# Order of DVE work in the last feed-forward block, with some products on ACT and four sums on ACT and POOL

**Profiler page.** One profiled execution on the slowest core, in us unless ns is written; L12 is line 12 of the kernel. 1 busy time (PEld: TensorE's weight loads), 2 busy tenths in 40 slices (PEclk: granted clock), 3 DMA queues, 4 the chain that ended last, 5 costly groups with the idle time before them and its releaser, 6 DMA issues.

```text
span 1723.7 us, 29795 instructions; the slowest of 8 cores (1709.8 to 1723.7 us)
## 1 busy us (share of the span) xinstructions
PE 1503.0 (87%) x11671; PEld 519.4 (30%) x11880; DVE 1122.3 (65%) x2128; ACT 1411.8 (82%) x1391; POOL 155.2 (9%) x233
## 2 busy tenths in 40 slices
PE   1469969999897999968899999999999999999974
PEld 0234423333232333312233233332322333222342
DVE  2798858887655556587288638637735745665586
ACT  1567859999999999998878998999898899899422
POOL 1101010000000000110021101001000100110001
PEclk9789989999999999969999999999999999999987
DMA  8764255553322221992545634534543442462012
GB/s 166 137 132 104 83 174 135 129 132 86 126 68 80 78 88 60 199 228 78 173 114 184 147 101 145 141 102 138 138 115 105 127 156 86 131 170 87 7 38 86
DMA packets 165047, 205.73 MB, mean 119 GB/s; under 512 B 109488, under 2 KB 118704, under 8 KB 164912
## 3 DMA queue, kind: packets, MB, share of 16 engines
q1 hardware_dynamic: 144736, 141.61, 31.6%
q0 software_dynamic: 20176, 62.20, 13.2%
HBM read 142.23 MB, written 49.28 MB: 111 GB/s over the span
## 4 chain that ended last, share of the span: by engine, by line
PE 72%; ACT 14%; DVE 5%; DMA 4%; issue 3%; SPq 0%; POOL 0%; DVEq 0%; another core or an unknown queue 0%; POOLq 0%; ACTq 0%
PE p_fil L517 27%; PE psc L893 15%; PE p_att L924 13%; ACT pt L909 9%; PE psc L517 5%; PE p_den L932 5%; DMA xn_fm<-xn_tm 2%; PE p_den L517 1%; PE p_att L517 1%; ACT w L741 1%; ACT bh L738 1%; ACT bh L701 1%; PE p_fil L771 1%; DMA s_k<-w 1%; DMA c_att<-s_att 1%
## 5 line engine op out<-in xcount | busy, mean ns | idle before, releaser
L909 ACT ACTIVATE pt<-psc 128x1024 bf16<-128x1024 f32 x1024 | 1019.8, 1030 | 138.8 <-PE psc L897 121.6
L893 PE MATMUL psc<-qsl,ksl 64*128 64x512 bf16 x1024 | 401.0, 394 | 50.8 <-ACT pt L909 35.6
L897 PE MATMUL psc<-qsl,ksl 64*128 64x512 bf16 x1024 | 402.1, 395 | 0.0
L924 PE MATMUL p_att<-pt,vsl 128*32 128x512 bf16 x4096 | 323.7, 393 | 28.5 <-ACT pt L909 21.2
L893 PEld LDWEIGHTS psc<-qsl,ksl 64*128 64x128 bf16 x1024 | 94.3, 93 | 470.7 <-issue 470.5
L932 PE MATMUL p_den<-pt,ones_bf 128*32 128x512 bf16 x2048 | 205.1, 389 | 0.0
L517 PE MATMUL p_fil<-xn_fm,w 128*128 128x512 bf16 x732 | 188.6, 390 | 5.1 <-issue 4.4
L517 PE MATMUL p_fil<-c_xk,w 128*128 128x512 bf16 (+1 forms) x433 | 114.0, 378 | 19.8 <-DVE c_xk L1239 12.6
L995 DVE CAST dsb<-p_den 128x512 bf16<-128x512 f32 x64 | 44.0, 688 | 123.3 <-PE p_den L932 123.0
L1113 POOL TENSOR_TENSOR c_sm<-c_sm,cst 128x1 f32<-128x1 f32 x96 | 65.0, 677 | 641.3 <-DVE c_sm L1111 619.6
L517 PE MATMUL p_fil<-w,c_ka 128*128 128x512 bf16 x374 | 104.4, 380 | 8.0 <-ACT pt L909 3.5
(11 more groups left out here) (182 smaller groups left out, 1880.4 us busy)
## 6 DMA issues: line engine op xcount, KB each, us to landing
ksl<-s_k SPq DMA_DIRECT2D x63, 512.0 KB, 4.6
vsl<-s_v SPq DMA_DIRECT2D x63, 512.0 KB, 5.1
xa<-x SPq DMA_DIRECT2D x32, 512.0 KB, 5.6
c_x<-x SPq DMA_DIRECT2D x32, 512.0 KB, 7.2
out<-c_x POOLq DMA_DIRECT2D x32, 512.0 KB, 3.2
s_k<-w POOLq DMA_DIRECT2D x8, 1024.0 KB, 5.4
s_v<-v_st POOLq DMA_DIRECT2D x16, 512.0 KB, 4.5
s_q<-w POOLq DMA_DIRECT2D x8, 1024.0 KB, 5.2
```

The costliest lines, as they stand in the source:

```text
L893: T(lambda t: t.matmul(reg[:, 0:512], ksl[sl][0:64, c * 128:(c + 1) * 128], qsl[sl][0:64, :], start=True, stop=True, skip_group_check=True ...
L897: tok = T(lambda t: t.matmul(reg[:, 512:1024], ksl[sl][64:128, c * 128:(c + 1) * 128], qsl[sl][64:128, :], start=True, stop=True, skip_gro ...
L909: B["exp"][g] = S(lambda s: s.activation(pt[g % NPT][:], psc[g % 2][:], AF.Exp, scale=0.125), [B["q"][g], B["pvg"].get(g - NPT, A["pt_free ...
L924: T(lambda t, c=c, g=g, k=k: t.matmul(p_att[k * 32:(k + 1) * 32, :], vsl[sl][:, c * 128 + k * 32:c * 128 + (k + 1) * 32], pt[g % NPT][:, ( ...
```

**Timings so far.**

| what | value |
|---|---|
| median time (3 runs, 1722.21 to 1722.62) | 1722.55 us |
| the profiled execution's own time | 1725.26 us |
| its span (slowest of 8 cores, which run 1709.8 to 1723.7) | 1723.7 us |
| PE busy, share of the span | 1503.0 us, 87% |
| ACT busy | 1411.8 us, 82% |
| DVE busy | 1122.3 us, 65% |
| POOL busy | 155.2 us, 9% |
| mean granted TensorE clock, by core | 0.956 to 0.963 |

**Task.**

```python
x = x + layernorm(attention(layernorm(x)))    # 16 x 2048 x 1024, 16 heads of 64
y = layernorm(x)
y_prev = y shifted by one token (zero ahead of the first)
xr = mu_r * y + (1 - mu_r) * y_prev           # per channel
xk = mu_k * y + (1 - mu_k) * y_prev
r = sigmoid(xr @ W_r.T)
k = square(relu(xk @ W_k.T))
x = x + layernorm(r * (k @ W_v.T))
```

**Patch.** In the last block, `b_norm` writes tiles 2 and 3 only when tiles 0 and 1 have issued their transposes; the slack of the tiles' DVE work goes from 0.4 (tiles 0, 1) and 0.05 (tiles 2, 3) to 1.5 and 1.0. The half mixes of that block get a slack of 3.0 (`xk`) and 2.0 (`xr`), and their products by the channel's factor may go to ACT. `c_last` for tiles 0 and 1 of the last block waits for the second half's `xk`. For the block ahead of it (n = 6) the output is made as an ACT activation (scale and bias of the gated product) and an addition on POOL, in place of an addition on ACT or DVE and a fused multiply and add on DVE. The last block's `c_last` gets statistics buffers of its own.

```diff
@@ -1026,11 +1026,13 @@
     def b_norm(s, qb, tr):
 
         yield p.till(*B["blk"][(s, qb)])
+        n7 = len(order_c) - 1
         for tt in range(4):
             j = tt % 2
             to = C["att"][tt] if (s, qb) == LAST else att_st[j]
             while (s, qb) == LAST and (C["att_n"][tt] < len(order_c) - 1 or
-                                       C["att_busy"][tt]):
+                                       C["att_busy"][tt] or
+                                       tt > 1 and len(C["c1"][n7]) < 2):
                 yield 0.2
             fr = C["att_free"][tt] if (s, qb) == LAST else B["ast_free"][j]
             yield from dve()
@@ -1065,8 +1067,8 @@
         c["xr"] = sb("c_xr", NCH * QB, BF16)
         c["ka"] = sb("c_ka", NCH * QB, BF16)
         c["k0"] = [sb("c_k0_%d" % i, QB, BF16) for i in range(2)]
-        c["st"] = [sb("c_st%d" % i, 12, F32) for i in range(12)]
-        c["mv"] = [sb("c_mv%d" % i, 8, F32) for i in range(3)]
+        c["st"] = [sb("c_st%d" % i, 12, F32) for i in range(16)]
+        c["mv"] = [sb("c_mv%d" % i, 8, F32) for i in range(4)]
         c["sm"] = [sb("c_sm%d" % i, 32, F32) for i in range(3)]
         for n in ["att_free", "x1_free"]:
             c[n] = [None] * 12
@@ -1164,7 +1166,9 @@
         x1 = C["x1"][(n % 3) * 4 + tt]
         mv0 = C["mv"][0][:, tt * 2:tt * 2 + 2]
         mv1 = C["mv"][1][:, tt * 2:tt * 2 + 2]
-        slack = 0.05 if n == len(order_c) - 1 and tt > 1 else 0.4
+        slack = 0.4
+        if n == len(order_c) - 1:
+            slack = 1.0 if tt > 1 else 1.5
         yield p.till(ta) + (0.0 if n == 7 else 2.0)
         tk = yield from stats(C["att"][tt], C["st"][tt], C["mv"][0], tt,
                               [ta], slack)
@@ -1208,7 +1212,7 @@
         C["xtm_busy"][j] = False
         C["c1"][n][tt] = C["xtm_free"][j]
 
-    def mixed(dst, mu, n, waits, half=None):
+    def mixed(dst, mu, n, waits, half=None, slack=0.4):
 
 
         xf = C["xf"][:].rearrange("p (c t) -> p c t", c=NCH)
@@ -1221,23 +1225,28 @@
         td = None
         for h in range(NCH // k):
             hs = slice(h * k, h * k + k)
-            yield from dve()
+            yield from dve(slack)
             td = V(lambda v, hs=hs: v.tensor_sub(
                 dst[:, hs, :], old[:, hs, :], cur[:, hs, :]),
                 rows + [C["halo"]] + waits, 1.22)
             yield p.till(td)
-        te = None
+        te = ts = None
         for ci in range(NCH):
-            yield from dve()
+            yield from dve(slack)
+            if half is not None and on_act(0.4, 0.22):
+                ts = S(lambda s_, ci=ci: s_.activation(
+                    dst[:, ci:ci + 1, :], dst[:, ci:ci + 1, :], AF.Identity,
+                    scale=smcol(mu, ci)), [td], 0.4)
+                continue
             te = V(lambda v, ci=ci: v.tensor_scalar(
                 dst[:, ci:ci + 1, :], dst[:, ci:ci + 1, :],
                 smcol(mu, ci), None, ALU.mult), [td],
                 0.35 if half is None else 0.22)
         for h in range(NCH // k):
             hs = slice(h * k, h * k + k)
-            yield from dve()
+            yield from dve(slack)
             td = V(lambda v, hs=hs: v.tensor_add(
-                dst[:, hs, :], dst[:, hs, :], cur[:, hs, :]), [te], 1.22)
+                dst[:, hs, :], dst[:, hs, :], cur[:, hs, :]), [te, ts], 1.22)
         mix_out.append(td)
 
     mix_out = []
@@ -1270,12 +1279,12 @@
                     len(C["xk_used"]) < n:
                 yield 0.2
             yield p.till(C["c1"][n][2 * h], C["c1"][n][2 * h + 1])
-            for dt in mixed(xk, "mukm1", n, C["xk_used"][n - 1:n], h):
+            for dt in mixed(xk, "mukm1", n, C["xk_used"][n - 1:n], h, 3.0):
                 yield dt
             C["mixk"][n + h] = mix_out.pop()
             while len(C["xr_used"]) < n:
                 yield 0.2
-            for dt in mixed(xr, "murm1", n, C["xr_used"][n - 1:n], h):
+            for dt in mixed(xr, "murm1", n, C["xr_used"][n - 1:n], h, 2.0):
                 yield dt
             C["mixr"][n + h] = mix_out.pop()
 
@@ -1401,15 +1410,18 @@
 
     def c_last(n, s, b, tg, tt):
 
-        while n == len(order_c) - 2 and n + 2 not in C["mixr"]:
+        end = len(order_c) - 1
+        while n == end - 1 and end + 1 not in C["mixr"] or \
+                n == end and tt < 2 and end + 1 not in C["mixk"]:
             yield 0.3
         g = g_of(n, tt)[0]
-        tk = yield from stats(g, C["st"][8 + tt], C["mv"][2], tt,
-                              tg)
+
+        m = 3 if n == end else 2
+        tk = yield from stats(g, C["st"][m * 4 + tt], C["mv"][m], tt, tg)
         k = (n % 3) * 4 + tt
         x1 = C["x1"][k]
         r0 = b * QB + tt * 128
-        mv = C["mv"][2][:, tt * 2:tt * 2 + 2]
+        mv = C["mv"][m][:, tt * 2:tt * 2 + 2]
         rs, nm, c2 = smt((n, 4, tt)), smt((n, 6, tt)), smt((n, 5, tt))
 
         for dt in norm_cols(mv, 4 * EPS, smt((n, 7, tt)), rs, (n, 6, tt),
@@ -1419,6 +1431,22 @@
         yield from dve()
         t2 = V(lambda v: v.tensor_add(nm, nm, c2),
                [t1, norm_out[(n, 5, tt)]], 0.16)
+        if n == end - 1:
+
+            i = (n - 1) % 3 * 4 + tt
+            y = C["x1"][i]
+            t3 = S(lambda s_: s_.activation(
+                y[:], g[:], AF.Identity, scale=rs, bias=nm),
+                [t2, C["x1_free"][i]], 1.06)
+            yield p.till(t3)
+            t4 = G(lambda g: g.tensor_tensor(x1[:], x1[:], y[:], ALU.add),
+                   [t3], 2.2)
+            C["g_free"][tt] = t3
+            C["x1_free"][k] = dma("g", lambda g: g.dma_start(
+                out=out_d[s, r0:r0 + 128, :], in_=x1[:]), "out%d" % k, [t4],
+                4.0)
+            C["last"].add((n, tt))
+            return
         if on_act(1.06, 0.75):
             t3 = S(lambda s_: s_.activation(x1[:], x1[:], AF.Identity,
                                             bias=nm), [t2], 1.06)
```

**After the run.** New time over old: 0.9978, so close to no change.

| | before | after |
|---|---|---|
| median time, us | 1723.13 | 1720.68 |
| ratio of the times, with its 95% interval | | 0.9978 (0.9969 to 0.9987) |
| the profiled execution's own time, us | 1725.26 | 1722.30 |
| its span, slowest of 8 cores, us | 1723.7 (core 6) | 1720.7 (core 4) |
| DVE busy, whole span, us | 1122.3 | 1115.4 |

The kernel became faster by 0.2%, about 3.8 us by the ratio, where 11 were forecast. The cores leave attention at times that differ by over 10 us within one execution, so the spans alone say little about the last 100 us. A better zero is in every trace: the reciprocal with which DVE ends attention (`rc<-p_den`, 128x8), the last of its kind on each core. The table counts from its start; each value is the mean of the 8 cores of one trace.

What follows compares the result with a forecast made beforehand. Behind the end of attention the order of DVE's queue was taken to set the time. The last sum was to end some 11 us earlier, stores following as before: 1722.5 - 11 = 1711.5 us, range 1704 to 1719.

Steps and rivals of the forecast that it cites:

- The direction: Whole kernel: faster by over 0.2%, chance 0.87; within 0.2%, 0.07; slower, 0.06.
- The first stop of PE: PE's wait for the first `xk` mix behind attention: 5.4 us and most of 2.6 us slow clock should go.
- The second mix: Second `xk` mix on DVE, spread over 8.4 us for some 4.1 of work: in one piece gives about 4 back.
- The second half's xk: Last block: `xk` ready about 8 us earlier, not 14, since tiles 2 and 3 start later and their statistics are awaited.
- about 30 us of DVE work: DVE's last stretch: about 30 us of work with less idle time, the last sum ending some 11 us earlier.
- The four sums: DVE's last stretch: four sums of 1.28 us, 5.1 us together, were subtracted from its work.
- The stores: Kernel's end, behind DVE's last sum: the stores, more spread, follow as before.
- The way to the other side: 1024-wide additions on POOL delay the norms' small powers while tiles 2 and 3 come late: 1728 us; slower had chance 0.06.

**Why the prediction was wrong.**

The main cause of the small gain: behind attention DVE sets the end, and its last sum moved by the work that was taken off it, not by the new order. Times below count from the start of the reciprocal with which DVE ends attention, the same zero in every trace, and are means of the 8 cores of one execution where no core is named; times above 1000 us are from the span's start, on the slowest core after the change. To its last sum DVE was busy 79.97 us before and 72.64 after the change, idle 17.1 and 19.0, so the sum came 5.4 us earlier.

With the new order alone, products and sums all on DVE, the kernel was no faster: the ratio of the times was 1.0018 (1.0001 to 1.0035), the end came at 108.54 us against 107.03, although PE's last matmul ended 4.3 us earlier. The order had moved some 4 us of DVE's work from ahead of the second half's first matmul (50.75 us before, 46.7 with the order alone) to behind it (29.2 and 33.9). Going on from there, 18 of the 32 products on ACT brought the end to 105.59 (with them the scheduler moved one addition from DVE to ACT), and the four sums on ACT and POOL to 103.96. So the 3.07 us are 1.5 lost by the order, 2.95 gained by the products and 1.6 gained by the sums. These are steps along one way, from one execution each: the products on ACT without the new order were not tried.

A rival is that PE's earlier end carries the last sum with it. It falls: with the four sums put back on DVE PE ended at 80.47 us, nearly as with the change (80.28), yet DVE's last sum came at 95.95 instead of 91.68.

**The direction** was right, and that DVE's order bounds the stretch. The size was wrong: 3.1 us from the reciprocal to the end, about 3.8 by the ratio, not 11.

**The first stop of PE, 5.4 us, and most of its 2.6 us of slow clock were to go.** Half of the stop went: it is 2.62 us on the slowest core, and the first half's matmuls start 2.74 us earlier. The slow clock behind it went on three cores (granted 1.00) and stayed on five (granted 0.51 to 0.55 over the 3.4 us behind the stop). The work of tiles 2 and 3 did not leave the place in front of the first mix: about 4.2 us of it still stands between the second transpose and that mix. Holding those tiles until the first mix was out did not help: the first half then started 1.0 us earlier, the second half 2.8 us later, and the end went to 106.90 (one execution).

**The second mix, in one piece, was to give about 4 us back.** It did: from subtraction to the end of the addition it took 3.8 us (1669.81 to 1673.64) instead of 8.1.

**The second half's xk was to be ready about 8 us earlier.** It was 5.05. Tiles 2 and 3 started later, as the prediction said, but it took off too little for that, and DVE stood idle 2.7 and 2.8 us ahead of two gated products that wait for PE, with the mix behind them in its queue. The transposes, issued at 1664.42, land in 3.1 us, at about 1667.5; the mix started at 1669.81. Putting the mix ahead of that product was not tried.

**Then about 30 us of DVE work were to run in a stretch with less idle time, so that the last sum ends some 11 us earlier.** This is the step that failed. The last sum came 5.4 us earlier. The work was sized well: 18.81 + 10.63 = 29.4 us on the slowest core from the second half's first matmul to the last sum. But that stretch took 34.1 us where it had taken 34.5, so the three us that were to come from it (11 less the 8 of the earlier start) did not come. With 30 us of work in 31.5 they needed idle time of about 1.5 us; it was 5.3 before and 4.7 after. The prediction counted the work and assumed the denser queue. What DVE waits for there is mostly ACT, which takes PE's first products behind the stop out of PSUM; POOL's powers, through which each norm goes, cost little. DVE's waits for both in this stretch on the slowest core (total, times, longest), then the wait for ACT before the change:

```profile
DVE c_ka L1310 <- ACT c_k L1301: 2.7, 4, 0.9
DVE c_sm L1118 <- POOL c_sm L1115: 0.5, 1, 0.5
```

```profile
DVE c_ka L1301 <- ACT c_k L1292: 2.5, 5, 1.4
```

That wait is as long in the new order as in the old.

**The four sums were to relieve DVE of 5.1 us.** In the new order they relieved it of 3.0: with them on DVE it was busy 75.67 us to its last sum, with them on ACT and POOL 72.64, and the sum came 4.3 us earlier, of which 1.6 reached the end. What is missing came back as holding: while POOL adds, a DVE operation that reads two tensors in SBUF waits, and two one-column operations of 0.15 us lasted 1.14 and 1.11. With only the four sums moved, in the kernel before, this took nearly all: DVE's busy time fell by 0.3 us, a sum of 1.28 us lasted 3.45 beside an addition of 2.35, and the time did not change (ratio 0.9998, 0.9987 to 1.0009).

**The stores were to follow as before.** They did not. Before, the last store was issued 0.3 us behind DVE's last sum, now 3.5 us behind it, because the fourth addition starts behind a store that waits for that sum and then takes 2.35 us. With this one sum back on DVE the last store is issued 0.3 us behind the last sum again, and the end comes at 102.97 us instead of 103.96. The ratio to the kernel before is then 0.9968 (0.9954 to 0.9982), which overlaps the change's 0.9978 (0.9969 to 0.9987), so the times alone do not show it faster than the change.

**The way to the other side**, POOL's additions holding up the powers of the norms, was a real mechanism but a smaller one, and it was not enough to make the change slower. One power stood behind an addition and a store: DVE had its input ready at about 1701.4, it was done at 1704.28.

The sum, corrected: 5.05 us from the second half's earlier start, 0.4 from the stretch behind it, less 3.2 between the last sum and the last store, plus 0.8 from the shorter way from the last store to the end, is 3.05. Of the 8 us between the forecast 11 and this, 3.0 are the second half's start, 2.6 the stretch behind it and 2.4 the way from the last sum to the end.

**What to carry to other kernels.**

Where one in-order engine is the bound over a whole stretch, count its busy and idle time from a fixed event to its last instruction: a stop of another engine that a new order shortens was worth nothing here as long as this engine's idle time stayed and no work left it. Before moving a sum from DVE to POOL, ask which DVE operations with two inputs will run beside it; ACT took 18 products without such holds. Keep what ends last out of a queue in which stores wait for another engine.

**What the runs showed of the hardware.**

In these traces a DVE operation and a POOL operation that each read two tensors in SBUF hold each other up: the one issued second ends only after the first is over. In the changed kernel, core 4, POOL's addition and DVE's one-column operation end together (1691.52 and 1691.54):

```profile
1689.17 2.35 POOL L1442 TENSOR_TENSOR c_x<-c_x,c_x 128x1024 f32<-128x1024 f32 x1
...
1690.40 1.14 DVE L1118 SCALAR_TENSOR_TENSOR c_sm<-c_mv,c_sm 128x1 f32<-128x1 f32 x1
```

Statistics of 0.68 us ran beside such additions at their usual length, and so did a gated product of 0.69 us, which reads one tensor in SBUF and one in PSUM. It goes the other way too: with the sums on DVE, POOL's powers of 0.55 us lasted 1.53 and 1.59 beside a sum. The Trainium skill, "SBUF — State Buffer", section "Who interferes with whom", says that a DVE instruction with two SBUF inputs contends with a GpSimd instruction that reads SBUF, that the ports they share are an exclusive lock, and that the order of issue decides which of the two blocks. The traces agree, with 0.15 us becoming as much as 2.29 where the addition on POOL was issued first.

A short stop did not always lower TensorE's clock. On core 4 after the change the stop was 2.62 us and the clock stayed at 1.00 (2.4 GHz); on core 6 it was 2.40 us, and the next 3.36 us were granted 0.50 (1.2 GHz). On core 0 the stop was 2.40 us as well, and the clock stayed at 1.00, so the length of the stop alone does not tell the two apart. With tiles 2 and 3 held longer, where the stop was 1.4 to 1.6 us, all 8 cores stayed at 1.00; before the change, with 5.1 to 5.4 us, all were granted 0.50 or 0.51 over the next 3.4 us. Windows of core 4, then of core 6, each the stretch behind the stop:

```profile
1648.14:1651.63 3.49, 3.49 (x33) 3.12 (x33) 3.42 (x9) 1.93 (x6) 0.10 (x1) 1.00 0.00 0
```

```profile
1645.52:1648.88 3.36, 3.36 (x16) 2.39 (x17) 3.09 (x6) 0.38 (x1) 0.00 (x0) 0.50 0.00 0
```

The cores of the changed kernel fall into the same two groups later: the second half's matmuls start at 56.6 us on the three that kept the clock and at 58.1 to 58.2 on the five that did not.
